# Spreading softmax reciprocals over the head rows: four transfers of 32 partitions in place of one with an outermost count of four

**Profiler page.** One profiled execution on the slowest core, in us unless ns is written; L12 is line 12 of the kernel. 1 busy time (PEld: TensorE's weight loads), 2 busy tenths in 40 slices (PEclk: granted clock), 3 DMA queues, 4 the chain that ended last, 5 costly groups with the idle time before them and its releaser, 6 DMA issues.

```text
span 764.2 us, 14196 instructions
## 1 busy us (share of the span) xinstructions
PE 686.0 (90%) x5840; PEld 449.4 (59%) x5840; DVE 475.5 (62%) x772; ACT 285.9 (37%) x449; POOL 260.8 (34%) x207
## 2 busy tenths in 40 slices
PE   3999999989899989999899979999899988997853
PEld 3989888867466646654556646664556543443321
DVE  4562514633566856786747665877647566967863
ACT  4443042373515242435133425253433334343221
POOL 3363130120315134334241534241543235355431
PEclk9999999999999999999989999999999989999967
DMA  9695633769442171235222363233312343211100
GB/s 344 207 364 169 215 98 109 222 216 298 118 167 57 36 223 34 81 94 166 63 80 69 80 177 80 50 101 119 101 47 80 122 118 79 97 57 62 53 27 27
DMA packets 45191, 93.71 MB, mean 123 GB/s; under 512 B 5176, under 2 KB 21560, under 8 KB 45112
## 3 DMA queue, kind: packets, MB, share of 16 engines
q1 hardware_dynamic: 42824, 84.43, 36.0%
q0 software_dynamic: 2304, 8.39, 2.8%
HBM read 70.65 MB, written 22.15 MB: 121 GB/s over the span
## 4 chain that ended last, share of the span: by engine, by line
PE 60%; DMA 21%; SPq 5%; DVE 4%; ACT 4%; POOL 3%; issue 2%; POOLq 0%; ACTq 0%
PE bank L788 14%; PE bank L701 14%; PE bank L814 6%; DMA wv_lo<-r_dram 5%; PE bank L663 4%; PE bank L676 4%; DMA k_stack<-k_dram 4%; DMA max_dram<-max_rows 3%; PE bank_s L720 3%; PE bank L836 3%; PE bank_o L752 3%; PE bank_s L738 3%; PE bank_d L757 3%; DMA r_dram<-r_sb 2%; PE bank L802 1%
## 5 line engine op out<-in xcount | busy, mean ns | idle before, releaser
L701 PE MATMUL bank<-act_t_hi,wq_hi 128*128 128x256 f16 x512 | 140.4, 274 | 0.0
L701 PE MATMUL bank<-act_t_lo,wq_hi 128*128 128x256 f16 x512 | 140.2, 274 | 0.0
L701 PE MATMUL bank<-act_t_hi,wq_lo 128*128 128x256 f16 x512 | 140.1, 274 | 0.0
L2191 DVE TENSOR_REDUCE neg_max<-bank_s 128x4 f16<-128x512 f32 x128 | 84.7, 684 | 54.2 <-PE bank_s L720 53.7
L1622 ACT ACTIVATE probs<-bank_s 128x512 f32<-128x512 f32 x128 | 73.0, 598 | 88.3 <-PE bank_s L738 66.7
L2808 POOL TENSOR_TENSOR wv_hi<-wv_hi,wv_lo 128x512 f32<-128x512 f32 x28 | 37.2, 1334 | 114.5 <-DMA wv_lo<-r_dram 108.2
L1658 ACT COPY q_t<-bank 128x1024 f16<-128x1024 f16 (+1 forms) x48 | 41.8, 871 | 74.3 <-PE bank L802 61.9
L2802 POOL TENSOR_TENSOR xs<-xb,inv_gate 128x1024 f32<-128x1024 bf16 x16 | 35.4, 2211 | 88.0 <-DVE xb L2221 88.0
L738 PE MATMUL bank_s<-q_stack,k_stack 97*128 97x512 f16 x128 | 45.1, 387 | 13.7 <-DMA q_stack<-max_dram 9.1
L701 PEld LDWEIGHTS bank<-act_t_hi,wq_hi 128*128 128x128 f16 x512 | 50.3, 98 | 10.3 <-issue 1.1
L701 PEld LDWEIGHTS bank<-act_t_lo,wq_hi 128*128 128x128 f16 x512 | 50.4, 98 | 9.6 <-issue 0.3
(11 more groups left out here) (145 smaller groups left out, 1372.1 us busy)
## 6 DMA issues: line engine op xcount, KB each, us to landing
q_stack<-q_dram SPq DMA_DIRECT2D x48, 256.0 KB, 4.4
inp<-in_x SPq DMA_DIRECT2D x16, 512.0 KB, 6.0
wv_lo<-r_dram SPq DMA_DIRECT2D x14, 512.0 KB
x<-in_x SPq DMA_DIRECT2D x11, 512.0 KB, 4.2
out<-x POOLq DMA_DIRECT2D x11, 512.0 KB, 3.0
q_dram<-q_st_hi SPq DMA_DIRECT2D x8, 512.0 KB, 4.0
q_dram<-q_st_lo SPq DMA_DIRECT2D x8, 512.0 KB, 5.1
w_gate<-in_ctx_t SPq DMA_DIRECT2D x6, 512.0 KB, 6.4
```

Of the source, the lines that this page charges most:

```text
L701: ins = nc.tensor.matmul(bank[:, :, jj, :], wq_sb[a][:, 2 * item + jj, kc, :], act_t[m][:, kc, :, :], start=(kc == 0 and (a, m) == PARTS[0 ...
L2191: nc.vector.tensor_reduce(neg_max[:, c:c + REP], bank_s[g % 2][:, :].rearrange("p (j n) -> p j n", j=REP), AX_X, ALU.max, negate=True).the ...
```

**Old kernel.**

- median of 3 runs (lowest to highest): 769.38 us (763.32 to 770.7)
- profiled execution: its time, its span: 766.03 us, 764.2 us
- TensorE busy: 686.0 us (90%)
- VectorE, ScalarE, POOL busy: 475.5, 285.9, 260.8 us
- POOL `norm` (L2808) idle for the spreading transfer `wv_lo<-r_dram`: 108.2 us in 13 waits
- share of the chain that ended last: PE, DMA: 60%, 21%
- of it, `wv_lo<-r_dram`: 5%

**Reference program.**

```python
scores = jnp.einsum('bhqd,bhkd->bhqk', q, k) * scale
probs = jax.nn.softmax(scores, axis=-1)
out = jnp.einsum('bhqk,bhkd->bhqd', probs, v)
...
x = x + _L0_xattn_ref(_layernorm(x, axis=-1), ctx_4096, ctx_4096, L0_xattn_Wq, L0_xattn_Wk, L0_xattn_Wv, L0_xattn_Wo)
x = x + _L0_ffn_ref(_layernorm(x, axis=-1), L0_ffn_w_gate, ..., L0_ffn_inv_inter)
```

**Change tried.**

`fill_r` issues four transfers, one for each group of 32 partitions, where it issued one whose source had an outermost count of four (a stride for the groups, then a stride of zero for the 32 copies). The semaphore's counts follow. The first matmuls of PV also wait for one reciprocal more: that of the round just before, in place of the one two rounds back.

```diff
@@ r_filled_by
-            return 32 * (r + 1) if is_first(p) else 16 * (r + 1) + 32
+            return 128 * (r + 1) if is_first(p) else 64 * (r + 1) + 128
@@ fill_r
                 for t0, t1 in halves:
-                    rows = r_dram[r].rearrange("(g c) n -> g c n", g=4)[:, REP * t0:REP * t1, :]
-                    rows = rows.rearrange("g c n -> g (c n)").unsqueeze(1).broadcast_to([4, HD, (t1 - t0) * REP * P])
-                    sp.dma_start(r_rows(p, t0, t1), rows).then_inc(r_filled, 16)
+                    for g in range(4):
+                        rows = r_dram[r].rearrange("(g c) n -> g c n", g=4)[g, REP * t0:REP * t1, :]
+                        sp.dma_start(r_rows(p, t0, t1)[HD * g:HD * g + HD, :],
+                                     rows.rearrange("c n -> (c n)").partition_broadcast(HD)).then_inc(r_filled, 16)
@@ pv
-                if t == 0 and needed(r - 1):
-                    pe.wait_ge(recip_done, r - 1)
+                if t == 0 and needed(r):
+                    pe.wait_ge(recip_done, r)
```

**Forecast.** TensorE was taken to set the length, busy for 686.0 of 764.2 us. Late V 3 us, two idle stretches 4 us, other rounds and serial end 4 us: 769.4 - 11 = 758 us, range 749 to 767.

**Effect.** Faster: a run takes 3.1% less time than it did.

The kernel took 742.62 us (median of four runs, 741.62 to 743.78) against 766.35 us of the kernel before, run beside it: a ratio of 0.969, 95% interval 0.9623 to 0.9757.

A forecast was written before the change was run, and what follows sets the result against it.

The forecast's parts named there:

- the outermost count sets the parallelism: In the spreading of reciprocals, count four fits four engines; four pieces use more, landing at 5 us, 4 to 5 earlier.
- the late V: Load of V issued behind the spreading transfer in one round, 10.65 us, holding up the PV matmuls: some 3 us gained.
- two stretches in which TensorE stood idle: TensorE idle 2.7 us in the stretch from 525 and 3.0 us in that from 630: perhaps 4 us gained.
- all else: Other rounds and the serial end together: 4 us gained.
- the new wait of PV: PV's wait on the reciprocal of the round just before: should cost nothing, as that reciprocal ends long before.
- The feared cost: Transfers still on few engines, landing at 9 us; 1.6 us of issue delays K and Q loads: about 774 us.

**Why the direction was right and the size was wrong.**

**The main cause.** The kernel became 24 us faster mainly because the spreading transfer, which copies each head's reciprocals to 32 partitions, no longer sits on few DMA engines, where it kept the small loads and stores queued behind it from landing. TensorE had stood idle for two of those, the load of V in one round and the row maxima in another. These two places gave 13.5 of the 23.5 us by which the profiled executions differ: 8.8 us of idle time, and 4.7 us in which the same matmuls behind the waits had run slower, at the lower clock. Over the whole kernel TensorE's idle time fell by 15.6 us (78.2 to 62.6) and its busy time by 7.9 us (686.0 to 678.1) for the same 5840 matmuls.

**Right: the outermost count sets the parallelism.** The prediction read two tenths of sixteen engines as the work of about four, and forecast that, cut into four pieces, it would land at 5 us in place of 9 or more. In the last round the time from the issue to the normalisation was 4.3 us in place of 9.0. That it is the count, and not the number of transfers, was shown by two runs: one single transfer with a count of 16 landed in 4.9 us and the kernel took 746.9 us; two transfers with a count of two needed 13.7 us at no more than one tenth of the engines, and the kernel took 855.3 us. The Trainium skill, "DMA: Bandwidth & Descriptors", section "Why a DMA increments its semaphore by 16 and not by 1", says that the number of engines is the largest one up to 16 that divides the slowest dimension (of a size above one) of both access patterns, and that transfers issued by SyncE take the lowest-numbered ones. The shares here agree (one tenth at two, two tenths at four, up to nine tenths at 16 and 32), and so do the 13.7 us of two transfers that did not run beside each other on engines of their own.

**Wrong: the terms of the sum.** The prediction added 3 us for the late V, 4 us for two stretches in which TensorE stood idle, and 4 us for all else: 11 us. Measured between the reciprocals of neighbouring rounds in the profiled executions, the round with the late V gave 7.6 us, and another, in which the row maxima were late, gave 5.9 us; the prediction had no term for that one. This is the step that failed: 13.5 us where the sum had 3. (Of the 15 us between forecast and measurement, 3 are the base: the forecast took its 11 us from 769.4 us, and beside the change the kernel before took 766.35 us.)

The other two terms held. The two rounds around the idle stretches gave 2.3 + 3.7 = 6.0 us. But with the old transfer in them they took 26.5 to 27.7 and 26.4 to 27.7 us in three profiled executions, so their gain is 3.4 to 6.0 us, and the forecast 4 lies in that. All else gave 4.0 us, as forecast, but as the net of 9.0 us won and 5.0 us lost in rounds that scatter by up to 3 us without any edit, so that this agreement is in part luck.

**The first reason: idle time was priced without the clock behind it.** The late V cost 4.77 us of idle TensorE, more than the 3 us put down for it (the prediction does not say why 3), and then 2.87 us in which the same 356 matmuls took longer (41.14 against 38.27 us). In the 5.27 us behind the wait the granted clock was 0.50, the lower level of 1.2 GHz; eight PV matmuls took 1.93 us there and 1.06 us without the wait. The late row maxima cost 4.07 us idle and 1.84 us at a lower clock (45.30 against 43.46 us for the same 379 matmuls). So the two waits had a second part of 4.7 us, more than half as long as the first. One of the two idle stretches shows it too: eight down matmuls behind a wait there, of 2.7 us, took 3.27 us, and 1.90 us after the change. The Trainium skill, "TensorE: Matmul & The Clock Gate", section "What's actually happening", says that the clock is lowered after idleness and that activity releases it again; the rows around the late V show both.

**The second reason: a neighbour in the queue was missed.** The prediction looked for what waits for the normalisation and found one load behind the transfer, not the other. In the round of the row maxima their store of 8 KB took 7.95 us from issue to landing, issued behind the spreading transfer, two loads of x and one of V; the reload followed, and TensorE waited 4.07 us. After the change the longest of these stores took 4.0 us (8.0 before). With the four transfers put into just these two rounds, and all others left as they were, the two rounds became as short as with the full change (38.53 and 43.47 us against 38.27 and 43.46), and the kernel gained 11 us (interval 5.9 to 16). With only the loads of x and V moved ahead of the unchanged slow transfer, the round of the late V became as short too (38.40 us from 45.91), though its normalisation began only 0.9 us earlier than before, counted from the round's reciprocal, and 6.3 us earlier with the change. So there the harm was done to the load behind and not to the normalisation. For the row maxima the order was not changed by itself.

**Right: the new wait of PV costs nothing that shows.** No wait of TensorE in the trace after names a reciprocal. It was not run by itself; with the old wait kept, the single transfer of count 16 had already brought the kernel to 746.9 us.

**The feared cost.** Four issues took 1.71 us where one took 0.54, and TensorE's waits for K grew from 7.2 to 12.2 us. Whether these belong together stays open: with the single transfer of count 16, which has no further issues of the spreading but three more of the store, the waits for K were 12.5 us, and with the loads of x and V moved ahead, which adds no issue at all, they were 9.9 us. They did not outweigh the gain.

**What to carry to other kernels.**

Read the DMA share while a transfer moves alone: two tenths says that it sits on a few of the sixteen engines, and a larger outermost count (16 or 32 here) cost only a few issues, or one store made four times larger. Price such a transfer by what is queued behind it and by what TensorE waits for, not by its own consumer alone; moving the loads of x and V ahead of it was worth 7.5 us in one round here. When TensorE's wait goes, add the slow matmuls behind it to the gain, from the busy time of the same matmuls with and without the wait.

**What the runs showed that was not expected.**

Splitting a broadcast can make it slower: two transfers with an outermost count of two took 13.7 us against some 9 for one with a count of four, and the kernel lost 91 us (855.3 against 764.3). And a load of 128 KB issued 1.1 us behind the slow transfer landed 10.65 us after its issue, 1.3 us after the normalisation that waited for the slow transfer had begun (383.29 and 381.99 us).
